# Two blocks of convolution-weight work moved, and expert outputs laid out per partition and loaded by two queues

## The chip, the cores and the metric

The kernel runs on one core of a Trainium2 chip. The metric is the device time of one execution in microseconds (us), lower is better. Five engines work side by side and meet at semaphores: PE (matrix products), DVE (VectorE), ACT (ScalarE), POOL (GpSimd) and SP, which only issues DMAs. 16 DMA engines move the data.

## The reference, cut to what matters

A network of two layers over x of 16 images, 64 channels, 28 x 28 pixels. Each layer has a convolution block and a mixture of experts over the 12,544 pixels ("tokens"), where each token goes to its best two experts.

```
x = x + conv_block0(layernorm_c(x))        # two 3x3 convolutions with binary weights:
                                           #   wb = sign(w - mean(w, axis=1)); three batch norms
t = tokens(x); t = t + ffn0(layernorm(t))  # 16 experts, top 2, weighted by the gates
x = x + conv1(layernorm_c(x))              # one 3x3 convolution, binary weights and inputs
t = tokens(x); t = t + ffn1(layernorm(t))  # 8 experts, top 2, hidden size 682
```

An expert layer's result for a token is the sum over its two choices k of gate(token, k) times the output of the chosen expert.

## The kernel before, in words

The images are held as X, 128 partitions (64 channels of the first eight images, 64 of the last eight) by 6272 columns. The work is written by hand for each engine, in order; an engine waits where the text says so, and what stands behind a wait on the same engine waits too.

**Start.** SP loads X in four pairs of DMAs, ACT the two 3x3 weights of layer 0 (into RSTG and CSTG, parts of RES). The first norm goes over 16 tiles of 392 columns. For each tile t the PE forms the channel mean (L687) into one of two banks, DVE subtracts it (`center(t)`, L1441), ACT squares the result (L1123), and the PE adds the squares up as the variance (L693). The PE's order is mean(t), var(t-2), mean(t+1), var(t-1); mean(t) waits for center(t-2). ACT takes a square root after the first eight variances, and again after the last. DVE's text begins with `conv_weights(0)` and `conv_weights(1)`, ahead of center(0): a reduction (L1418), a scaling (L1419), a subtraction into CTMP (L1421) and a copy back to RSTG or CSTG (L1423). ACT takes the signs from there (`conv_sign`): for the first weight behind the first square root, for the second behind the last.

**Experts.** Tokens are dispatched: POOL scatters each token's row to a DRAM buffer sorted by expert (L588, one indirect DMA per column of 128 tokens and choice). Each row carries a word that says to which row of the DRAM buffer `ybuf` its expert's output shall go; POOL makes these words once, as ROUTE (two iotas). Tiles of 256 slots (first layer, 113 tiles, ring of 8 buffers) or 512 slots (second, 56 tiles, ring of 4) go through the expert's matrices, and POOL scatters each tile's output rows of 256 bytes to `ybuf` with indirect DMAs of 128 rows (L611), two or four a tile. The buffers of a tile, the words (DIS) among them, are taken again by the tile one ring later, when the scatters have landed.

In `ybuf` the row of token column i (0 to 48), partition p and half s is `k*12544 + i*256 + p*2 + s`. So one partition's values of one column are 2 rows, 512 bytes in one run, and the next column's lie 64 KB further.

**Combine.** When all scatters have landed, SP loads choice 0 into A and choice 1 into B, in seven pieces each, A and B by turns (L522). The columns form 13 groups of four (the last has one); piece 0 is group 0 (256 KB a buffer), pieces 1 to 5 are two groups each (512 KB), piece 6 the last two (320 KB). DVE multiplies A by the gates (L2006), POOL multiplies B (L657), for every third group DVE adds B to A (L1997), the PE turns the sums (L1082) and DVE adds them to X (L1989). For the first expert layer this runs in chunks inside the second layer's routing: the first chunk needs groups 0 to 3, so pieces 0 to 2; the others come later. For the second it is the end of the kernel, and SP writes X out in four pairs as groups get done (L530).

Of the kernel before, what the change touches and what calls it, by code (L numbers as in the profile page):

```python
# [4 lines left out]
F32, F16, BF16 = mybir.dt.float32, mybir.dt.float16, mybir.dt.bfloat16  # L5
I32, U32 = mybir.dt.int32, mybir.dt.uint32
ACT = mybir.ActivationFunctionType
ALU = mybir.AluOpType
# [4 lines left out]
N, C, H, W = 16, 64, 28, 28  # L13
PIX = H * W
HALVES = 2
# [5 lines left out]
P = 128  # L21
TT = COLS // P
NTOK = TT * HALVES
TOKENS = N * PIX
TAPS = 9
# [3 lines left out]
TRASH = 40000  # L29
# [51 lines left out]
L0 = Layer("ffn0", 16, 128, 256, 8, 128, 4, 3, (), 0.0)  # L81
L1 = WideLayer("ffn1", 8, 682, 512, 4, 128, 1, 4, (1, 4), 1e-9)
# [13 lines left out]
def program(nc, x_in, d, out):  # L96
    ctx = ExitStack()
    with ctx:
# [5 lines left out]
        def sem(name):  # L104
            if name not in sems:
                sems[name] = ctx.enter_context(nc.semaphore(name))
            return sems[name]
# [3 lines left out]
        A = sb("A", [P, COLS])  # L111
        B = sb("B", [P, COLS])
        PAD = sb("PAD", [P, PER, H + 2, W + 2], BF16)
        ROWS = sb("ROWS", [P, NTOK, WORDS], I32)
        WSTK = sb("WSTK", [P, max(l.E * l.stk for l in LAYERS)], F16)
# [19 lines left out]
        ROUTE = sb("ROUTE", [P, TOPK, NTOK], I32)  # L135
# [45 lines left out]
        RSTG = RES[0:C, 0:TAPS * C]  # L181
# [2 lines left out]
        AB = [WSTK[:, 2048 + i * 2 * PIX:2048 + (i + 1) * 2 * PIX].bitcast(F32) for i in range(2)]  # L184
        ABV = WSTK[:, 8192:8192 + 2 * 4 * W].bitcast(F32)
        CMEAN = BNS[0:C, 0:TAPS]
        CTMP = WSTK[0:C, 10240:10240 + 2 * TAPS * C].bitcast(F32)

        NH = NCT // 2
        VROWS = HALVES * NH  # L190
# [210 lines left out]
            return LAYERS.index(l) * len(CHUNKS) + index + 1  # L401


        @block.sync
        def _(sp):
            for j in range(0, PER, 2):
# [21 lines left out]
            for l in LAYERS:  # L428
                t = l.tag
# [84 lines left out]
                    load(i, i % l.ring)  # L514


                for v in range(l.ring):
                    sp.wait_ge(sem(f"{t}_scattered{v}"), len(range(v, l.tiles, l.ring)) * l.QS * 16)
                for n, groups in enumerate(YPIECES):
                    a, b = groups[0][0], groups[-1][1]  # L520
                    for k, buf in enumerate((A, B)):
                        sp.dma_start(buf[:, a * P:b * P].rearrange("p (i r) -> p i r", i=b - a),  # L522
                                     ybuf[t][k * TOKENS + a * P * HALVES:k * TOKENS + b * P * HALVES, :]
                                     .rearrange("(i p s) c -> p i (s c)", p=P, s=HALVES))\
                            .then_inc(sem(f"y_loaded{n}"), 16)

            for j in range(0, PER, 2):
                sp.wait_ge(sem("ffn1_added"), added((j + 2) * PIX))
# [7 lines left out]
        def _(pool):  # L536
# [34 lines left out]
            link(pool.iota(EOT[:, :], pattern=[[1, EOT.shape[1]]], base=0, channel_multiplier=0))  # L571
            link(pool.tensor_copy(TILEF[:, :], EOT[:, :]))
            for k in range(TOPK):
                link(pool.iota(ROUTE[:, k, :], pattern=[[-P * HALVES, TT], [-1, HALVES]], base=TRASH - k * TOKENS,
                          channel_multiplier=-HALVES))

            for l in LAYERS:
                link(pool.memset(GW[l.tag][:, :], 0.0))
# [528 lines left out]
        def _(act):  # L1107
# [4 lines left out]
            def conv_sign(i):  # L1112
                act.wait_ge(sem("conv_centered"), i + 1)
                if i:
                    act.wait_ge(sem("conv_turned"), i)
                src = (RSTG if i == 0 else CSTG).rearrange("p (t o k) -> p t o k", t=TAPS, o=1)
                act.activation(CSG.rearrange("p (t s k) -> p t s k", t=TAPS, s=2),
                               src.to_broadcast([C, TAPS, 2, C]), ACT.Sign).then_inc(sem("conv_signs"), 1)

# [61 lines left out]
            def route(l):  # L1181
                t = l.tag
                g = 0
                for c, groups in enumerate(CHUNKS):
                    n = 2 * (groups[-1][1] - groups[0][0])
                    if l is L1:
                        norm2(c)
                    if l is L0:

                        for j in images(c):  # L1190
                            act.wait_ge(sem("x1_sum"), j + 1)
                            act.activation(B[:, j * PIX:(j + 1) * PIX], B[:, j * PIX:(j + 1) * PIX], ACT.Relu, bias=BNS[:, 9:10])\
                                .then_inc(sem("x1_relu"), 1)
                    for j, (a, b) in enumerate(groups):
                        act.wait_ge(sem("ln_centered"), counted(l, g + j))
                        act.activation(B[:, a * P:b * P], A[:, a * P:b * P], ACT.Square).then_inc(sem("ln_squared"), 1)
                    act.wait_ge(sem("ln_var"), counted(l, g + len(groups) - 1))
                    act.activation(STD[:, 0, 0:n], ps[5][:, n * l.E:n * (l.E + 1)], ACT.Sqrt, bias=EPS[:, 0:1])\
                        .then_inc(sem("ln_std"), 1)
                    for j, (a, b) in enumerate(groups):  # L1200

                        act.wait_ge(sem("ln_normed"), counted(l, g + j))
                        act.activation(ROWS[:, 2 * a:2 * b, 0:C // 2].bitcast(F16),
                                       NORMED[(g + j) % 2][:, 0:(b - a) * P].rearrange("p (n c) -> p n c", c=C),
                                       ACT.Copy, scale=TOKSCALE).then_inc(sem("ln_high"), 1)
                    g += len(groups)
                    act.wait_ge(sem("route_gap"), chunk_events(l, c))
                    act.activation(TOKV[:, 2, 0:n], TOKV[:, 2, 0:n], ACT.Exp).then_inc(sem(t + "_exp"), 1)
                    if l.eps_gate:
                        act.wait_ge(sem(t + "_shifted"), c + 1)  # L1210
                        act.activation(rview(3, l, n), rview(3, l, n), ACT.Exp).then_inc(sem(t + "_exp"), 1)
# [188 lines left out]
            route(L0)  # L1400
            prep(L0)
            experts(L0)
            route(L1)
            wide_prep()
            wide_experts()


        @block.vector
        def _(dve):
# [2 lines left out]

            def conv_weights(i):
                src = RSTG if i == 0 else CSTG
                dst = src
                dve.wait_ge(sem(f"conv_w{i}"), 16)
                w = src.rearrange("p (i t) -> p t i", t=TAPS)
                link(dve.tensor_reduce(CMEAN, w, AX.X, ALU.add))  # L1418
                link(dve.tensor_scalar(CMEAN, CMEAN, 1.0 / C, None, ALU.mult))  # L1419
                tmp = CTMP.rearrange("p (t i) -> p t i", t=TAPS)  # L1420
                link(dve.tensor_tensor(tmp, w, CMEAN.rearrange("p (t o) -> p t o", o=1).to_broadcast([C, TAPS, C]),  # L1421
                                       ALU.subtract))
                dve.tensor_copy(dst, CTMP).then_inc(sem("conv_centered"), 1)  # L1423

            def conv_copy(i):

# [5 lines left out]
                                    ps[7][half(s), :].bitcast(BF16)[:, 0:TAPS * C].rearrange("p (t o) -> p t o", t=TAPS))\  # L1432
                        .then_inc(sem("cw_copied"), 1)


            conv_weights(0)
            conv_weights(1)

            def center(t):
                dve.wait_ge(sem("norm_mean"), t + 1)  # L1440
                dve.tensor_tensor(A[:, col(t)], X[:, col(t)], ps[t % 2][:, 0:CT], ALU.subtract).then_inc(sem("norm_centered"), 1)  # L1441

            def rstd(h):
                dve.wait_ge(sem("norm_std"), h + 1)
                dve.reciprocal(RSTD[h][0:VROWS, :], RSTD[h][0:VROWS, :]).then_inc(sem("norm_rstd"), 1)
# [8 lines left out]

            for t in range(NH + LATER):
                center(t)
            rstd(0)
            for t in range(NH + LATER, NCT):
                center(t)
# [594 lines left out]
```

## Time and profile before

| | |
|---|---|
| median of three runs | 1580.45 us (1574.91 to 1583.52) |
| the profiled execution | 1582.78 us, span of its instructions 1581.0 us |
| busy share | PE 62%, DVE 61%, ACT 46%, POOL 68% |
| first norm and fold, up to convolution 0 | 0 to 72 us |
| handover between the expert layers | 737 to 795 us |
| combine and output at the end | 1541 to 1581 us |

Busy shares are means over stages with different limits. The span runs from the first to the last instruction. What a change in one stage is worth is read in that stage.

### The profile page before, as it was taken

What the parts mean: (1) busy time and instruction counts of PE and PEld (TensorE: products, weight loads), DVE (VectorE), ACT (ScalarE), POOL (GpSimd) and SP (SyncE); (2) the same over time, 40 slices, a digit from 0 to 9 for tenths busy, and PEclk for the clock granted to TensorE, in tenths of its full rate; (3) what the DMA queues carried; (4) which work ended last, traced back from release to release, by engine and by line L of the source; (5) the groups of instructions that cost most, each with busy time, mean ns of one, the idle gap of its engine ahead of it and who ended that gap; (6) DMA issues with size and microseconds to landing.
All of it is one profiled execution on the core that took longest, in us unless ns stands there. A gap on an engine that the chain in (4) does not pass through costs nothing.

```text
span 1581.0 us, 27347 instructions
## 1 busy us (share of the span) xinstructions
PE 973.6 (62%) x6672; PEld 603.1 (38%) x6673; DVE 965.2 (61%) x1717; ACT 720.3 (46%) x1165; POOL 1080.8 (68%) x1045
## 2 busy tenths in 40 slices
PE   6685333120076767772674542249999999999955
PEld 1243232120043334431353331145555555555535
DVE  5666756640054444442545654527989999999955
ACT  2231212130065555550222221267878888888840
POOL 5000677777657777776276777774888888888884
PEclk9898555555576555555787775559999999999988
DMA  4000000221122222223200003511222222222209
GB/s 91 4 0 0 21 26 24 49 69 30 29 63 68 63 64 64 63 56 92 72 24 22 25 26 66 122 46 33 58 54 51 58 55 55 58 57 57 59 17 244
DMA packets 178204, 84.42 MB, mean 53 GB/s; under 512 B 110671, under 2 KB 162956, under 8 KB 178157
## 3 DMA queue, kind: packets, MB, share of 16 engines
q1 hardware_dynamic: 150972, 57.43, 15.7%
q0 software_dynamic: 26944, 25.97, 5.3%
q10 hardware_dynamic: 240, 0.44, 0.1%
q8 instruction: 23, 0.38, 0.1%
q14 instruction: 25, 0.20, 0.0%
HBM read 30.07 MB, written 33.33 MB: 40 GB/s over the span
## 4 chain that ended last, share of the span: by engine, by line
POOL 43%; issue 30%; PE 11%; DVE 7%; DMA 4%; SPq 3%; POOLq 1%; ACT 1%; DVEq 0%; ACTq 0%
POOL rows_ffn L588 23%; POOL y_ffn L611 17%; PE bank L760 4%; POOL A L341 3%; DMA y_ffn<-A,DIS 2%; SPq L522 1%; PE bank L1082 1%; DMA B<-y_ffn 1%; PE bank L687 1%; PE bank L693 1%; PE bank L701 1%; PE bank L796 1%; SPq L486 1%; PE bank L814 0%; SPq L472 0%
## 5 line engine op out<-in xcount | busy, mean ns | idle before, releaser
L588 POOL DMA_INDIRECT rows_ffn<-ROWS,IDX x392 | 402.2, 1026 | 296.2 <-DVE IDX L1695 175.2
L611 POOL DMA_INDIRECT y_ffn<-A,DIS x450 | 485.5, 1079 | 136.6 <-issue 102.3
L923 PE MATMUL bank<-RINS,WSTK 128*128 128x512 f16 x1232 | 303.8, 382 | 29.3 <-DMA IDS<-rows_ffn 14.8
L1295 ACT ACTIVATE B<-bank,SCL 128x1024 f32<-128x1024 f32 x168 | 187.3, 1115 | 81.5 <-PE bank L923 81.4
L943 PE MATMUL bank<-FB,A 128*128 128x128 f16 (+1 forms) x2464 | 167.7, 221 | 17.9 <-POOL A L341 17.9
L943 PEld LDWEIGHTS bank<-FB,A 128*128 128x128 f16 (+1 forms) x2464 | 149.6, 99 | 70.0 <-POOL A L341 36.4
L1301 ACT ACTIVATE A<-B 128x1024 f16<-128x1024 f32 x168 | 175.9, 1047 | 0.8 <-DVE B L1895 0.8
L923 PEld LDWEIGHTS bank<-RINS,WSTK 128*128 x1232 | 114.4, 98 | 147.8 <-issue 61.0
L341 DVE TENSOR_TENSOR A<-B,A 128x512 f16<-128x512 f32 x168 | 166.5, 991 | 3.5
L1889 DVE SCALAR_TENSOR_TENSOR B<-bank,SCL,B 128x1024 f32<-128x1024 f32 x112 | 143.8, 1284 | 38.2 <-ACT B L1295 25.2
L341 POOL TENSOR_TENSOR A<-B,A 128x512 f16<-128x512 f32 x112 | 132.6, 1184 | 28.0 <-DVE A L341 26.7
L1009 PE MATMUL bank<-XS,WSTK 128*128 128x256 f16 x452 | 112.8, 400 | 50.0 <-DVE A L1948 47.1
L998 PE MATMUL bank<-ident,RINS 128*128 128x128 f16 x226 | 41.5, 284 | 123.9 <-DMA RINS<-rows_ffn 90.9
L1948 DVE SCALAR_TENSOR_TENSOR A<-bank,FB,A 128x256 f32<-128x256 f32 x113 | 54.6, 484 | 99.6 <-PE bank L1009 90.2
L1347 ACT ACTIVATE XS<-bank 128x256 f16<-128x256 f16 x113 | 43.4, 384 | 143.4 <-PE bank L998 142.0
L760 PE MATMUL bank<-PAD,CW 128*128 (+1 forms) x432 | 84.1, 360 | 13.5 <-DVE PAD L1490 7.2
L1931 DVE TENSOR_SCALAR DIS<-RINS 128x2 uint32<-128x2 int32 x113 | 19.3, 171 | 118.4 <-DMA y_ffn<-A,DIS 118.4
L1082 PE MATMUL bank<-ident,A 128*128 128x128 f32 x196 | 42.2, 334 | 75.9 <-DVE A L2006 30.7
L1009 PEld LDWEIGHTS bank<-XS,WSTK 128*128 x452 | 52.0, 116 | 85.8 <-issue 73.9
L998 PEld LDWEIGHTS bank<-ident,RINS 128*128 128x128 f16 x226 | 17.0, 108 | 167.6 <-issue 129.6
L1025 PE MATMUL bank<-FB,A 128*128 128x128 f16 x452 | 67.5, 300 | 5.1 <-DVE A L1937 5.0
L760 PEld LDWEIGHTS bank<-PAD,CW 128*128 128x128 bf16 x432 | 44.8, 104 | 54.1 <-issue 17.0
(255 smaller groups left out, 1560.4 us busy)
## 6 DMA issues: line engine op xcount, KB each, us to landing
FB<-RES SPq DMA_DIRECT2D x56, 192.0 KB
RINS<-rows_ffn SPq DMA_DIRECT2D x113, 65.0 KB
y_ffn<-A,DIS POOLq DMA_INDIRECT x450, 2.2
rows_ffn<-ROWS,IDX POOLq DMA_INDIRECT x392, 2.2
A<-y_ffn SPq DMA_DIRECT2D x10, 512.0 KB, 7.4
B<-y_ffn SPq DMA_DIRECT2D x10, 512.0 KB, 7.3
FB<-RES SPq DMA_DIRECT2D x113, 33.5 KB
X<-in_x SPq DMA_DIRECT2D x8, 392.0 KB, 9.4
```

The lines of the kernel that those rows point to most:

```text
L341: return eng.tensor_tensor(dst, HIDW[p][s, cols], high, ALU.subtract)
L588: pool.indirect_dma_start(scr[t], bass.IndirectOffsetOnAxis(ap=IDX[:, k, n:n + 1], axis=0), ROWS[:, n, :], None).then_inc(sem(f"{t}_dispat ...
L611: pool.indirect_dma_start(ybuf[t], bass.IndirectOffsetOnAxis(ap=DI[t][v][:, q:q + 1], axis=0), YG[t][v][:, q, :], None, bounds_check=TOPK ...
L760: m = pe.matmul(ps[bank + u][:, 0:CT], CW[i][:, t, :], PAD[:, bass.ds(j, 1), u * ROWSH + ky:u * ROWSH + ky + ROWSH, kx:kx + W] .rearrange( ...
L923: m = pe.matmul(duo[up_place(v, p, w)][:, h * l.S:(h + 1) * l.S], WSTK[:, bass.ds(e * l.stk + (2 * n + part) * P, P)], XSW[v], start=(part ...
L943: m = pe.matmul(ps[6 + v % 2][:, q * P:(q + 1) * P], part[p][0:r, at], w, start=(k == 0 and q == 0 and part is HHW), stop=last, skip_group ...
L998: m = pe.transpose(XT[u][:, q * P:(q + 1) * P], RIN[t][v][:, q, 0:C].bitcast(F16), ident16[:, :])
L1009: m = pe.matmul(ps[1 + 2 * w + parity(u, k)][0:l.sizes[k], 0:l.S], WSTK[:, bass.ds(e * l.stk + ((w * l.K + k) * 2 + part) * l.R, l.sizes[k])],
L1025: m = pe.matmul(ps[5 + u][:, q * P:(q + 1) * P], part[b][0:r, q * P:(q + 1) * P], w, start=(k == 0 and q == 0 and part is HH), stop=(k == ...
L1295: act.activation(SILW[b], duo[up_place(v, p, 0)], ACT.Silu, scale=SCL[:, 11:12]).then_inc(sem("silu"), 1)
L1301: act.activation(HHW[p], HIDW[p], ACT.Copy).then_inc(sem("hidden_high"), 1)
L1889: dve.scalar_tensor_tensor(HIDW[p], src, SCL[:, 12:13], SILW[b], ALU.mult, ALU.mult)\
```

## The change

`conv_weights(0)` and `conv_weights(1)` move from the head of DVE's text to behind center(3) and center(7). They no longer copy the result back: each weight has its own CTMP, and ACT takes the signs from there.

The row of a token in `ybuf` becomes `k*12544 + p*98 + 2*i + s`: the 98 rows of one partition follow one another, and a piece is one run per partition, 512 bytes for each of its columns, so 2 to 4 KB. ROUTE's iotas and the loads follow. The loads move into `fetch_outputs`: SP calls it for choice 0 and A, ACT for choice 1 and B, behind its part of each expert layer; both first wait for all scatters.

```
-        CTMP = WSTK[0:C, 10240:10240 + 2 * TAPS * C].bitcast(F32)
+        CTMP = [WSTK[0:C, 10240 + i * 2 * TAPS * C:10240 + (i + 1) * 2 * TAPS * C].bitcast(F32) for i in range(2)]
...
+        def fetch_outputs(eng, l, k, buf):
+
+            t = l.tag
+            for v in range(l.ring):
+                eng.wait_ge(sem(f"{t}_scattered{v}"), len(range(v, l.tiles, l.ring)) * l.QS * 16)
+            for n, groups in enumerate(YPIECES):
+                a, b = groups[0][0], groups[-1][1]
+                eng.dma_start(buf[:, a * P:b * P],
+                              ybuf[t][k * TOKENS:(k + 1) * TOKENS, :].rearrange("(p n) c -> p (n c)", p=P)[:, a * P:b * P])\
+                    .then_inc(sem(f"y_loaded{n}"), 16)
...
-                for v in range(l.ring):
-                    sp.wait_ge(sem(f"{t}_scattered{v}"), len(range(v, l.tiles, l.ring)) * l.QS * 16)
-                for n, groups in enumerate(YPIECES):
-                    a, b = groups[0][0], groups[-1][1]
-                    for k, buf in enumerate((A, B)):
-                        sp.dma_start(buf[:, a * P:b * P].rearrange("p (i r) -> p i r", i=b - a),
-                                     ybuf[t][k * TOKENS + a * P * HALVES:k * TOKENS + b * P * HALVES, :]
-                                     .rearrange("(i p s) c -> p i (s c)", p=P, s=HALVES))\
-                            .then_inc(sem(f"y_loaded{n}"), 16)
+                fetch_outputs(sp, l, 0, A)
...
-                link(pool.iota(ROUTE[:, k, :], pattern=[[-P * HALVES, TT], [-1, HALVES]], base=TRASH - k * TOKENS,
-                          channel_multiplier=-HALVES))
+                link(pool.iota(ROUTE[:, k, :], pattern=[[-HALVES, TT], [-1, HALVES]], base=TRASH - k * TOKENS,
+                          channel_multiplier=-NTOK))
...
-                src = (RSTG if i == 0 else CSTG).rearrange("p (t o k) -> p t o k", t=TAPS, o=1)
+                src = CTMP[i].rearrange("p (t o k) -> p t o k", t=TAPS, o=1)
...
             experts(L0)
+            fetch_outputs(act, L0, 1, B)
             route(L1)
             wide_prep()
             wide_experts()
+            fetch_outputs(act, L1, 1, B)
...
-                tmp = CTMP.rearrange("p (t i) -> p t i", t=TAPS)
-                link(dve.tensor_tensor(tmp, w, CMEAN.rearrange("p (t o) -> p t o", o=1).to_broadcast([C, TAPS, C]),
-                                       ALU.subtract))
-                dve.tensor_copy(dst, CTMP).then_inc(sem("conv_centered"), 1)
+                dve.tensor_tensor(CTMP[i].rearrange("p (t i) -> p t i", t=TAPS), w,
+                                  CMEAN.rearrange("p (t o) -> p t o", o=1).to_broadcast([C, TAPS, C]),
+                                  ALU.subtract).then_inc(sem("conv_centered"), 1)
...
-            conv_weights(0)
-            conv_weights(1)
-
...
             for t in range(NH + LATER):
                 center(t)
+                if t in (3, 7):
+                    conv_weights(t // 4)
```

## Rows read from the trace of the kernel before

**Rows 1.** The page, the chain that ended last, shares by engine.
```profile
POOL 43%; issue 30%; PE 11%; DVE 7%; DMA 4%; SPq 3%; POOLq 1%; ACT 1%; DVEq 0%; ACTq 0%
```
**Rows 2.** Timeline, 0 to 30 us: start, duration, engine, line, operation, [idle before <-releaser].
```profile
6.26 6.10 POOL L555 MEMSET PAD<- 128x7200 bf16 x1 [0.15 <-POOL EPS L553]
...
6.57 6.09 DVE L1423 COPY RES<-WSTK 64x576 f32<-64x576 f32 x1
...
8.30 2.95 PE L687 MATMUL bank<-X,ones_mean 128*128 128x392 f32 x4 [8.30 <-DMA X<-in_x]
...
12.59 1.15 DVE L1418 TENSOR_REDUCE BNS<-RES 64x9 f32<-64x576 f32 x1
...
14.04 1.17 DVE L1421 TENSOR_TENSOR WSTK<-RES,BNS 64x576 f32<-64x576 f32 x1
...
15.61 1.02 DVE L1441 TENSOR_TENSOR A<-X,bank 128x392 f32<-128x392 f32 x2
...
16.21 1.68 PE L687 MATMUL bank<-X,ones_mean 128*128 128x392 f32 x2 [4.96 <-DVE A L1441]
...
21.89 0.93 PE L687 MATMUL bank<-X,ones_mean 128*128 128x392 f32 x2
...
23.51 0.93 PE L687 MATMUL bank<-X,ones_mean 128*128 128x392 f32 x2
```
**Rows 3.** Windows at the start: busy us by engine, granted PE clock, DMA share, GB/s.
```profile
16.00:22.00 6.00, 5.79 (x9) 1.38 (x10) 1.75 (x4) 1.94 (x4) 4.83 (x17) 0.55 0.53 78
22.00:30.00 8.00, 8.00 (x21) 1.95 (x21) 2.81 (x5) 2.29 (x5) 3.24 (x4) 1.00 0.04 5
```
**Rows 4.** Timeline of the handover, 728 to 800 us.
```profile
738.90 0.62 SPq L522 DMA_DIRECT2D B<-y_ffn  x1
...
749.05 0.69 DVE L2006 TENSOR_TENSOR A<-A,GATES 128x512 f32<-128x512 f32 x1 [1.49 <-DMA B<-y_ffn]
...
756.59 2.50 ACT L1150 ACTIVATE B<-A 128x392 f32<-128x392 f32 x4 [37.93 <-DVE A L1480]
```
**Rows 5.** Timeline of the end, 1530 to 1582 us.
```profile
1543.95 2.69 SPq L522 DMA_DIRECT2D A<-y_ffn  x1
...
1550.23 2.14 DVE L2006 TENSOR_TENSOR A<-A,GATES 128x512 f32<-128x512 f32 x2 [3.90 <-DMA B<-y_ffn]
...
1553.77 0.69 DVE L2006 TENSOR_TENSOR A<-A,GATES 128x512 f32<-128x512 f32 x1 [1.41 <-DMA B<-y_ffn]
...
1565.10 0.69 DVE L2006 TENSOR_TENSOR A<-A,GATES 128x512 f32<-128x512 f32 x1 [0.51 <-DMA B<-y_ffn]
```
**Rows 6.** Windows while X, the first expert weights, and y are loaded.
```profile
8.00:12.00 4.00, 2.95 (x4) 1.18 (x4) 4.00 (x1) 0.00 (x0) 4.00 (x1) 1.00 1.04 218
...
745.00:749.00 4.00, 3.72 (x20) 3.46 (x20) 2.14 (x2) 0.00 (x0) 3.00 (x2) 0.56 1.20 291
...
316.00:318.00 2.00, 0.66 (x6) 0.66 (x7) 0.00 (x0) 0.00 (x0) 1.64 (x2) 0.50 1.31 221
```
**Rows 7.** DMA, GB/s in 40 equal slices, of 1543 to 1553 and 1562 to 1581.
```profile
GB/s 119 102 332 318 315 342 346 283 211 229 213 199 203 221 258 324 324 328 320 320 289 334 305 299 305 303 277 231 272 309 301 307 307 295 295 281 283 283 307 297
...
GB/s 291 291 289 289 291 296 306 379 352 365 350 211 53 13 0 224 211 198 198 258 317 231 53 0 224 198 211 185 264 304 258 264 310 291 238 291 218 112 13 0
```
**Rows 8.** Instructions by line, first expert layer up to 505 us: scatters, words.
```profile
L611 POOL DMA_INDIRECT y_ffn<-A,DIS x46: 984/984/1218, 444.5 to 503.1; - x46
...
L1931 DVE TENSOR_SCALAR DIS<-RINS x31: 155/168/335, 438.7 to 505.4; 128x2 uint32<-128x2 int32 x31
```
**Rows 9.** Instructions on DIS, second expert layer up to 1210 us.
```profile
L611 POOL DMA_INDIRECT y_ffn<-A,DIS x57: 972/994/1797, 1092.7 to 1209.1; - x57
L1307 ACT ACTIVATE DIS<-IDS x17: 192/193/195, 1075.2 to 1204.9; 128x4 uint32<-128x4 int32 x17
```
**Rows 10.** The page, DMA issues: median us to landing.
```profile
y_ffn<-A,DIS POOLq DMA_INDIRECT x450, 2.2
rows_ffn<-ROWS,IDX POOLq DMA_INDIRECT x392, 2.2
```

More of the change, by code:

```diff
@@ L1414, in conv_weights @@
                 src = RSTG if i == 0 else CSTG
-                dst = src
                 dve.wait_ge(sem(f"conv_w{i}"), 16)
```

## Prediction

> **What bounds the kernel now.** I read the chain that ended last first, because it says which engine a saving must shorten. POOL holds 43% of it [rows 1]: the indirect transfers of the two dispatches and the scatters of the first expert layer, one after the other. The change alters no instruction count there. It touches three other places, so I read the timeline at each.
>
> At the start, look for what the PE waits for. It forms the first two column means from 8.30 to 11.25, then stands still for 4.96 us until DVE centers the first tile at 15.61 [rows 2]. DVE is late because it works on the convolution weights, and of that 6.09 us is one copy of 64x576 numbers. It runs for exactly as long as POOL's clearing of PAD (6.26 to 12.36) lies beside it; the same copy for the second weight fits into the 0.40 us between 15.21 (14.04 + 1.17) and 15.61. After the pause the PE's pairs (a mean and a variance product) are slow: two from 16.21 to 21.89, 2.84 each, then 1.62; the granted clock is 0.55 in that stretch and 1.00 behind it [rows 2, 3]. The two levels are 1.2 and 2.4 GHz.
>
> At the handover from the first expert layer to the second, look for what the last needed DVE step waits for. Column group 3 (the last that the first chunk needs) is gated at 749.05, when piece 2 of A and B has landed [rows 4]. At the end of the kernel the same loads feed the combine, and DVE waits for them three times once it has begun: 3.90, 1.41 and 0.51 us [rows 5]. In between the DMA engines are full at about 291 GB/s, in pieces of 512 bytes [rows 6].
>
> **The change, part by part.**
>
> *Weights of layer 0.* Both copies go (6.09 and at most 0.40 us) and the rest moves behind centers 3 and 7. Center 0 is then free to start when its mean is there. The two means take 2.95 us, so mean 0 is done at about 9.8; the first two centers took 1.02, so center 0 ends by some 10.4, before the PE is done with mean 1 at 11.25 [rows 2]. The pause goes whole: 4.96 us. The PE then works on without a gap. What the clock does then no row shows. Two pairs at the low level took 21.89 - 16.21 = 5.68 us, at the high one they would take 2 x 1.62 = 3.24, so the bounds of this term are 0 and 2.4. The PE will then have been busy since 8.30 and not have stood still, which speaks against 0; the first two means are themselves slow (1.48 each), which speaks against 2.4. I take the middle, 1.2. Against this stand the two moved blocks: each is 15.21 - 12.59 = 2.62 us of DVE. The banks are two deep, and once center t may start, the PE still has a variance, a mean and a variance to do (3 x 0.8 = 2.4 us) before it needs that center's result. A block between two centers makes the next one late by 0.56 + 2.62 - 1.62 = 1.6, and with its own 0.56 that is inside 2.4. So it costs about nothing; I put 0.2 each for queueing. If that cover is gone it costs 1.6 each. First term: 4.96 + 1.2 - 0.4 = 5.8 us, bounds 4.96 - 3.2 = 1.8 and 4.96 + 2.4 = 7.4.
>
> ACT reads the first centered weights in `conv_sign(0)`, which stands behind the square root of all eight variances of the first half, and so behind center 7: they are there by then, and that costs nothing. The second buffer lies in free space and makes nobody wait. The later stages up to the first expert layer are started by data and move with the start.
>
> In its new place the subtraction, which has two SBUF inputs, meets POOL's short operations that read SBUF. The Trainium skill (SBUF — State Buffer, Who interferes with whom) says that such an instruction waits for such a POOL instruction and that the 2-port copy is shut out too; no row here shows it for this subtraction, and by it an estimate of a few tenths would come off the gain.
>
> *Rows of one partition in one run.* The two iotas stay two, and the scatter's count and its 256-byte rows stay; only addresses change. Each load goes from 512-byte pieces to 2 to 4 KB per partition, 128 pieces a load. The rate of such pieces into 128 partitions is not in the trace. The nearest rows: 291 GB/s for 512-byte pieces; 218 and 221 GB/s for X (3136 bytes) and the first expert weights (512 bytes), both into 64 partitions, so there the size of the piece made no difference and the half set of partitions is what they share [rows 6]; 318 to 346 in the first slices of the end's loads, before a dip to 199 that lies where SP's fifth issue takes 2.69 us; and 306 to 379 where the last loads run beside stores of 3136 bytes [rows 5, 7]. I take 350, which the engines reach, with bounds 218 and 379.
>
> Handover: pieces 0 to 2 of both buffers are 2.5 MB of 1024 KB, 2.62 MB. At 291 that is 9.0 us, at 350 7.5: 1.5 us. Bounds: at 218 it is 12.0, a loss of 3.0; at 379 6.9, a gain of 2.1. DVE, POOL and PE behind it move by as much, since piece 1 comes earlier too.
>
> End: DVE starts on groups 1 and 2 when piece 1 is there (1.57 MB: 5.4 us at 291, 4.5 at 350: 0.9, and 0.6 for the dip, some 1.5 us at 210 in place of 350, which lies in just this stretch). Of the later waits of 1.41 and 0.51 I take 0.5 and 0.5. From there DVE's own work is the bound, so faster loads buy no more. Sum 2.5 us; bounds -5 (at 218 the 6.42 MB of the loads take 29.4 in place of 22.1 us, of which some 2 us are slack) and 4.0 (all three waits gone but the arrival itself).
>
> *ACT issues half the loads.* Seven issues a layer; an issue that isn't held up took 0.62 [rows 4], so 4.4 us. ACT is idle there for 37.93 us until 756.59, and at the end it has nothing left; behind its wait for the scatters only those squares are queued. Cost nothing, at most 4.4 if ACT were needed. The Trainium skill (DMA: Bandwidth & Descriptors, Issuing engines are not separate DMA queues) says that all queues share the same 16 engines and that a second issuer saves issue time only. The full engines in [rows 6] agree. The same page (iDMA fabric, the load stream of 4 KiB rows) has 408.7 GB/s; by that estimate handover and end together would give some 1.8 us more than my 350.
>
> **Sum.** 5.8 + 1.5 + 2.5 = 9.8 us. The profiled execution took 1582.78 with a span of 1581.0; it goes to 1573.0. It lies 2.3 above the median of the three runs (1580.45), so the median goes to **1570.7 us**, 0.62% less.
>
> **Rivals.**
> 1. *The loads gain nothing*: 512 bytes were already enough, and the engines stay at 291. For it: the engines are full now, and X's larger pieces ran no faster than the weights' small ones. Against: 379 beside stores. Left are the start and some 0.6 us for the dip: 1580.45 - 6.4 = 1574.0.
> 2. *Large pieces run like X*, at 218. For it: X is the only load of such pieces. Against: the 64 partitions. 1580.45 - 5.8 + 3.0 + 5.0 = 1582.7.
> 3. *Slower (the other side): scatters land late.* A tile's rows now lie 25,088 bytes apart from partition to partition, over 3.2 MB. In the first expert layer this can't hurt soon: POOL had started 46 scatters (tile 22 of 0 to 112) when DVE wrote the destination words of tile 30, so the outputs of some five tiles wait in POOL's queue [rows 8]. The second has a ring of four: ACT writes the words of tile 16 at 1204.9, for which the 52nd scatter must have landed; 57 started from 1092.7 to 1209.1, 2.08 us each, so the 52nd at about 1198.7, and with 2.2 us to landing some 4 us are left [rows 9]. Above a landing of some 6 us each further us would cost 56 tiles / 4 = 14 us. Landing at 7.2: 1570.7 + 1.2 x 14 = 1587. Against: the dispatch scatters already go to places spread over all experts, and land in the same median 2.2 us [rows 10].
> 4. *The start gains little*: the moved blocks stall the PE by their full 1.6 each and the clock stays low. 1.8 in place of 5.8: 1574.7.
>
> **How the numbers follow.** About 0.5% (8 us) is what a measurement of this kernel tells from no change. Forecast 0.64; rival 1 0.19; rival 2 0.07; rival 3 0.04; rival 4 0.06. The forecast's own range, with rates of 320 to 379 and the clock's bounds, is 1567 to 1573. For 8 in 10 it must reach over rivals 1 and 4, plus the 2 to 3 us by which the three runs differ: 1563 to 1577. Faster than 1572.5 is most of the forecast (0.55) and a quarter of rivals 1 and 4 (0.06): 0.61. Slower than 1588 is only part of rivals 2 and 3: 0.05. The rest is 0.34.
>
> **What would show it.** In the new profile: the first center at about 10 and no PE pause after 11.25; both weight blocks of about 2.6 us between centers with the PE hardly waiting; the stages behind it some 5.8 us earlier. Loads of y in 2 to 4 KB pieces at 350 GB/s or so, no issue above 1 us on SP or ACT; group 3 gated some 7.3 us earlier in total (5.8 + 1.5); at the end no wait of DVE for a load after the second. Scatters still landing in about 2.2 us. I am wrong if the PE pauses behind centers 3 and 7, if the loads stay at 291 or below, or if the expert stages change length.

## The result, and the profile of the changed kernel

The changed kernel takes 1565.82 us (median of 5 runs, 1563.23 to 1568.4) against 1578.15 us for the kernel before (median of 5, 1574.91 to 1583.52): a ratio of 0.9914, 95% interval 0.9892 to 0.9937. A second measurement beside other experiments gave 0.9916 (0.9896 to 0.9936). The forecast was 1570.7 us, a ratio of 0.9938. The time lies inside the range of 1563 to 1577, and 1.2 us below the forecast's own range of 1567 to 1573. Of the 4.9 us between forecast and measurement 2.3 come from the kernel before, which took 1578.15 here and not the 1580.45 that the sum started from; the rest is that the change gave 12.3 us in place of 9.8.

The two profiled executions lie 18.1 us apart in span (1581.0 and 1562.9), more than the medians do. So single executions were compared stage by stage, and the same stages were read in eleven more kernels.

The chain that ended last (the page) has the shares it had, to one point [rows 1]:
```profile
POOL 43%; issue 31%; PE 10%; DVE 7%; DMA 4%; SPq 2%; ACT 1%; POOLq 1%; ACTq 0%; DVEq 0%
```

**Start.** The timeline of the changed kernel, 0 to 30 us: start, duration, engine, line, operation, count, [idle before <- what ended it].
```profile
6.24 6.10 POOL L559 MEMSET PAD<- 128x7200 bf16 x1 [0.15 <-POOL EPS L557]
...
8.66 4.26 PE L691 MATMUL bank<-X,ones_mean 128*128 128x392 f32 x6 [8.66 <-DMA X<-in_x]
...
10.35 0.56 DVE L1442 TENSOR_TENSOR A<-X,bank 128x392 f32<-128x392 f32 x1 [10.35 <-PE bank L691]
...
13.93 0.93 PE L691 MATMUL bank<-X,ones_mean 128*128 128x392 f32 x2
...
15.38 1.18 DVE L1423 TENSOR_REDUCE BNS<-RES 64x9 f32<-64x576 f32 x1
...
15.55 0.93 PE L691 MATMUL bank<-X,ones_mean 128*128 128x392 f32 x2
...
16.59 0.17 DVE L1424 TENSOR_SCALAR BNS<-BNS 64x9 f32<-64x9 f32 x1
16.79 1.18 DVE L1425 TENSOR_TENSOR WSTK<-RES,BNS 64x576 f32<-64x576 f32 x1
...
21.64 3.29 POOL L584 MEMSET CW<- 128x1152 bf16 x3
...
23.06 0.77 DVE L1424 TENSOR_SCALAR BNS<-BNS 64x9 f32<-64x9 f32 x1
...
25.57 0.93 PE L691 MATMUL bank<-X,ones_mean 128*128 128x392 f32 x2 [0.24 <-DVE A L1442]
```
The first center starts at 10.35, not 15.61 [rows 2], and the PE's pause of 4.96 us is gone. The fifth mean starts at 15.55 where it started at 21.89, and from 13.93 the pairs of products run at 1.62 us each, with a granted clock of 1.00 from 13.93 to 22.00. The moved blocks take 2.59 us (15.38 to 17.97) and 3.20 us; the second is longer because its scaling step takes 0.77 in place of 0.17 while POOL clears CW. Only behind it does the PE wait, 0.24 us.

**Loads.** Windows over the loads of y in the first layer of the changed kernel: stretch, length, busy us of PE, PEld, DVE, ACT and POOL, granted clock, DMA share, GB/s.
```profile
736.00:740.00 4.00, 3.42 (x16) 3.45 (x17) 2.47 (x3) 0.00 (x0) 2.31 (x2) 0.50 1.02 418
740.00:744.00 4.00, 3.55 (x29) 3.36 (x29) 3.74 (x5) 0.00 (x0) 4.00 (x4) 0.93 1.04 414
```
In 40 slices of 730 to 752 us, GB/s:
```profile
GB/s 1 0 0 104 115 331 384 458 387 454 387 447 402 432 425 410 432 402 432 402 387 439 387 432 425 395 380 425 397 404 389 390 354 59 28 23 5 0 0 0
```
The rate is 414 to 418 where it was 291 [rows 6], it climbs there without the dip of [rows 7] (that one is at the end of the kernel before), and neither issuer is held up: in the timeline (730 to 800 us) each needs some 3.7 us for its seven loads, 0.53 each.
```profile
730.85 3.65 SPq L411 DMA_DIRECT2D A<-y_ffn  x7
730.86 3.72 ACTq L411 DMA_DIRECT2D B<-y_ffn  x7
...
740.21 1.03 DVE L2009 TENSOR_TENSOR A<-A,GATES 128x512 f32<-128x512 f32 x1 [0.42 <-DMA B<-y_ffn]
...
749.03 3.40 POOL L661 TENSOR_TENSOR B<-B,GATES 128x512 f32<-128x512 f32 x4 [0.37 <-DMA B<-y_ffn]
...
752.53 1.16 DVE L1490 SCALAR_TENSOR_TENSOR A<-B,PRM,A 128x392 f32<-128x392 f32 x2 [2.50 <-ACT B L1159]
...
754.36 6.29 PE L764 MATMUL bank<-PAD,CW 128*128 128x392 bf16 x36 [0.16 <-DVE PAD L1493]
...
779.55 1.01 POOL L592 DMA_INDIRECT rows_ffn<-ROWS,IDX  x1 [27.11 <-DVE IDX L1698]
```
Group 3 is gated at 740.21 where it was 749.05 [rows 4]. What follows is the part that no term of the forecast held. POOL's last four gates end at 752.43, before DVE compares the first image for the second conv at 752.53. In the kernel before they lie beside it (timeline, 728 to 800 us):
```profile
760.49 4.38 POOL L657 TENSOR_TENSOR B<-B,GATES 128x512 f32<-128x512 f32 x4 [2.18 <-DMA B<-y_ffn]
761.03 2.25 DVE L1487 SCALAR_TENSOR_TENSOR A<-B,PRM,A 128x392 f32<-128x392 f32 x2 [2.50 <-ACT B L1155]
...
764.67 8.34 PE L760 MATMUL bank<-PAD,CW 128*128 128x392 bf16 x36 [1.56 <-DVE PAD L1490]
...
792.66 1.01 POOL L588 DMA_INDIRECT rows_ffn<-ROWS,IDX  x1 [27.80 <-DVE IDX L1695]
```
The pair of compares took 2.25 us there and takes 1.16 now; the PE waited 1.56 us for it and waits 0.16. So a lead of 8.84 us at group 3 (749.05 to 740.21) has become 13.11 us at the first dispatch of the second layer (792.66 to 779.55).

**End.** The timeline of the changed kernel, 1524 to 1563 us.
```profile
1532.95 2.14 DVE L2009 TENSOR_TENSOR A<-A,GATES 128x512 f32<-128x512 f32 x2 [2.32 <-DMA B<-y_ffn]
...
1535.52 1.02 DVE L2009 TENSOR_TENSOR A<-A,GATES 128x512 f32<-128x512 f32 x1 [0.43 <-DMA B<-y_ffn]
```
DVE's waits for loads of 3.90, 1.41 and 0.51 us [rows 5] are now 2.32, 0.43 and none. From the first issue of a load to the end it takes 36.89 us (1526.01 to 1562.9); it was 39.22 (1541.78 to 1581.0). The second expert layer kept its length, 477.1 us in both from its first transposes (1064.67 before, 1048.92 after) to the first load of y, and the scatters still land in 2.2 us, as in [rows 10] (the page, DMA issues):
```profile
y_ffn<-A,DIS POOLq DMA_INDIRECT x450, 2.2
```

### The profile page after: what moved, and what is told of

The parts are those of the page before. It is cut to its first block, busy times and chain, and to the rows that moved or that the text cites. A ratio compares the mean times of both kernels' runs of the same rounds, so it can differ in the third digit from the quotient of the medians.

```text
span 1562.9 us, 27351 instructions
## 1 busy us (share of the span) xinstructions
PE 961.0 (61%) x6672; PEld 595.5 (38%) x6673; DVE 956.9 (61%) x1715; ACT 718.7 (46%) x1165; POOL 1076.5 (69%) x1045
## 4 chain that ended last, share of the span: by engine, by line
POOL 43%; issue 31%; PE 10%; DVE 7%; DMA 4%; SPq 2%; ACT 1%; POOLq 1%; ACTq 0%; DVEq 0%
POOL rows_ffn L592 23%; POOL y_ffn L615 16%; PE bank L764 4%; POOL A L341 3%; DMA y_ffn<-A,DIS 3%; DMA B<-y_ffn 1%; PE bank L1086 1%; PE bank L691 1%; SPq L498 1%; PE bank L697 1%; SPq L484 1%; PE bank L800 1%; SPq L494 1%; PE bank L927 0%; PE bank L705 0%
## 5 line engine op out<-in xcount | busy, mean ns | idle before, releaser
L341 POOL TENSOR_TENSOR A<-B,A 128x512 f16<-128x512 f32 x112 | 132.3, 1181 | 28.1 <-DVE A L341 26.7
L1951 DVE SCALAR_TENSOR_TENSOR A<-bank,FB,A 128x256 f32<-128x256 f32 x113 | 54.6, 483 | 98.4 <-PE bank L1013 89.0
L764 PE MATMUL bank<-PAD,CW 128*128 (+1 forms) x432 | 80.4, 350 | 12.3 <-ACT PAD L1172 6.3
L831 PE MATMUL bank<-FB,before 128*128 128x352 bf16 (+3 forms) x10 | 3.8, 377 | 99.9 <-DVE FB L1674 99.9
```

The source lines that it names most:

```text
L341: return eng.tensor_tensor(dst, HIDW[p][s, cols], high, ALU.subtract)
L764: m = pe.matmul(ps[bank + u][:, 0:CT], CW[i][:, t, :], PAD[:, bass.ds(j, 1), u * ROWSH + ky:u * ROWSH + ky + ROWSH, kx:kx + W] .rearrange( ...
```

## Experiments

All ratios are to the kernel before, measured beside it on the same chip, with their 95% interval. After the twelve runs one table can be made from the timelines of all kernels. "Start" is when POOL's first dispatch of the first layer begins. The next three columns count from the first issue of a load of y in the first layer: to the gating of group 3, to the first conv of the second layer's first chunk, and to the first dispatch of that layer. "End" goes from the first issue in the second layer to the end of the span. All are in us, of one execution each. The same kernel profiled twice (changed and e9) differs by 2.1 in the start and 1.2 in the dispatch, so single differences of that size mean little.

| kernel | weights | loads | start | group 3 | conv | dispatch | end |
|---|---|---|---|---|---|---|---|
| before | head | SP, 512 B | 164.1 | 11.68 | 27.30 | 55.29 | 39.22 |
| e1 | moved | SP, 512 B | 158.2 | 12.12 | 27.96 | 55.94 | 39.33 |
| e6 | head, no copy | SP, 512 B | 161.8 | 12.10 | 27.42 | 52.73 | 40.19 |
| e11 | moved, copy | SP, 512 B | 159.5 | 11.99 | 28.14 | 53.80 | 38.96 |
| e12 | head, PAD later | SP, 512 B | 157.0 | 12.00 | 27.45 | 55.43 | 39.29 |
| e4 | head | SP, 512 B, gates held | 163.2 | 11.88 | 25.69 | 52.26 | 38.88 |
| e3 | head | SP and ACT, 512 B | 164.0 | 13.04 | 29.91 | 55.10 | 40.41 |
| e2 | head | SP, 2-4 KB | 165.3 | 10.77 | 25.42 | 52.00 | 38.60 |
| e8 | moved | SP, 2-4 KB | 155.8 | 11.51 | 25.96 | 52.30 | 38.56 |
| changed | moved | SP and ACT, 2-4 KB | 159.6 | 9.36 | 23.51 | 48.70 | 36.89 |
| e9 (changed again) | moved | same | 157.4 | 9.03 | 23.18 | 49.85 | 36.72 |
| e5 | moved | same, gates beside | 156.6 | 9.25 | 25.24 | 50.53 | 36.67 |
| e7 | moved | same, two adds | 156.8 | 9.25 | 24.51 | 49.70 | 35.62 |
| e10 | moved | same, two adds at the end | 159.6 | 9.23 | 23.68 | 48.86 | 34.81 |

**The weights alone**: all edits of the change but those of the loads and of `ROUTE`.
```
-            conv_weights(0)
-            conv_weights(1)
...
             for t in range(NH + LATER):
                 center(t)
+                if t in (3, 7):
+                    conv_weights(t // 4)
```

> The kernel before with the change of the conv weights alone (no copy, two buffers, blocks behind centers 3 and 7); loads of y as before. The forecast's start term: the PE's pause of 4.96 us is gone, the first center lies at about 10.4, the second half of the norm runs at the full clock, and the first expert layer starts 5 to 6 us earlier; in all -5.8 us, a ratio of about 0.9963 (bounds 1.8 to 7.4 us: 0.9989 to 0.9953). Rival 4 (the moved blocks stall the PE, the clock stays low): -1.8 us, 0.9989. Third possibility, from the trace after, where the lead fell from 6.1 to 4.5 us in the conv stage: a lower clock there takes back about 1.5 us for good, -4.3 us, 0.9973.

Measured: 0.9954 (0.9936 to 0.9972), 7 us. The first of the three stands. The lead lost in one conv stage was no cost of the change: here the first dispatch is 5.9 us earlier than in the kernel before.

**The new layout alone**, all loads from SP. The numbering in ROUTE changes as in the whole change; the lines below show the loads.
```
-  sp.dma_start(buf[:, a * P:b * P].rearrange("p (i r) -> p i r", i=b - a), ...
+  sp.dma_start(buf[:, a * P:b * P],
+               ybuf[t][k * TOKENS:(k + 1) * TOKENS, :].rearrange("(p n) c -> p (n c)", p=P)[:, a * P:b * P])
```


> The kernel before with the new layout of y alone: one run per partition, but SP issues the loads of both buffers in the old order; weights as before. Theory from the two traces: the pieces of 2 to 4 KB set the rate, so about 410 GB/s with SP alone too; group 3 is gated some 2.3 us earlier than without, POOL's gating no longer lies beside DVE's compare steps in the first chunk, which gives another 2 to 5 us up to the first dispatch of the second layer, and the end gives 2.3: in all -6.5 to -10 us, a ratio of 0.9937 to 0.9959. Rival, the two load terms as predicted and nothing behind them: -4.0 us, 0.9975. Rival: one issuer is held up (issues of 2 to 3 us), the rate stays near 300 GB/s and the gain under 2 us, above 0.9987.

Measured: 0.9977 (0.996 to 0.9995), 3.6 us: less than my theory, and near the sum of the first rival, though not made up of its parts. The plateau is there, but ahead of it the rate falls (windows from 736 us, columns as above):
```profile
736.00:737.50 1.50, 0.00 (x0) 0.00 (x0) 0.00 (x0) 0.00 (x0) 0.00 (x0) 0.50 1.03 339
737.50:740.00 2.50, 0.39 (x2) 0.42 (x3) 1.57 (x1) 0.00 (x0) 1.05 (x1) 0.50 0.81 241
740.00:744.00 4.00, 3.37 (x16) 3.08 (x16) 1.72 (x2) 0.00 (x0) 1.68 (x2) 0.50 1.02 392
```
In the dip the DMA engines are only 81% busy. Six loads had been issued by 737.06, and the longest later issue takes 1.36 us, from 737.71, inside the dip; which of the two holds up the other is not shown. Group 3 gains only 0.9 us on the kernel before and the end 0.6. Against the mean of the five kernels with the old loads (before, e1, e6, e11, e12) group 3 comes 1.2 us earlier, and the conv gains 1.0 more, since POOL's last gates are over at 756.90 and the compares, from 757.95, take 1.16 us.

**The second issuer alone**, pieces of 512 bytes.
```
+            fetch_outputs(act, L0, 1, B)
...
+                eng.dma_start(buf[:, a * P:b * P].rearrange("p (i r) -> p i r", i=b - a),
+                              ybuf[t][k * TOKENS + a * P * HALVES:k * TOKENS + b * P * HALVES, :]
+                              .rearrange("(i p s) c -> p i (s c)", p=P, s=HALVES))\
```

> The kernel before with ACT issuing the loads of the second buffer and nothing else: pieces of 512 bytes, weights as before. Theory: the 16 engines, not the issuer, set the rate: it stays at about 291 GB/s and only the dip at SP's fifth issue goes, -0.6 us, a ratio of 0.9990 to 1.0000. Rival: a second queue is what lifted the rate, so 350 GB/s or more here too and -4 to -6 us, 0.9962 to 0.9975.

Measured: 1.0012 (0.9996 to 1.0028), no gain. GB/s in 40 slices of 735 to 762 us:
```profile
GB/s 0 0 56 128 244 328 345 313 292 291 291 291 291 291 289 291 290 291 291 288 291 291 290 289 303 291 300 292 291 291 290 289 291 290 291 187 57 21 10 0
```
The dip is gone, the plateau is 291 as with one issuer, and both issuers are held up (14.86 and 18.18 us for seven loads). Group 3 comes 1 us later than with SP alone (13.04 against 11.7 to 12.1): it may be that with two full queues the later pieces take a share of the engines from those needed first; that was not tested.

**POOL's last gates held back**, in the kernel before.
```
+  if l is L0 and n == 5:
+      pool.wait_ge(sem("conv2_signed"), images(0).stop)
```


> The kernel before with one wait more: in the first layer's combine POOL gates the last four groups (9 to 12) only when the first chunk's two images have been compared, so its gating no longer lies beside DVE's compare steps. Theory (POOL's gating slows DVE's steps with two SBUF inputs, the PE then waits and its clock falls): the first two compares take about 1.2 us in place of 2.25, the PE's conv starts some 1.8 us earlier and runs in 6.3 to 7 us in place of 8.34, and the first dispatch of the second layer starts 1.8 to 4.6 us earlier: a ratio of 0.9971 to 0.9989. Rival (the difference behind the handover was only the clock of one execution): the compares get faster but the time stays within 1 us. Other side: the held gates come late for the second chunk and it gets slower by 1 to 3 us.

Measured: 0.9992 (0.9973 to 1.001). Timeline, 735 to 790 us:
```profile
759.83 1.16 DVE L1489 SCALAR_TENSOR_TENSOR A<-B,PRM,A 128x392 f32<-128x392 f32 x2 [2.50 <-ACT B L1157]
...
761.65 7.67 PE L762 MATMUL bank<-PAD,CW 128*128 128x392 bf16 x36
...
763.74 3.41 POOL L659 TENSOR_TENSOR B<-B,GATES 128x512 f32<-128x512 f32 x4 [6.67 <-DVE PAD L1492]
```
The compares are back at 1.16 us and the conv starts 1.6 to 2.5 us earlier than in the five kernels without the hold. The products themselves took 7.67 us and not the 6.3 to 7 I expected. The time is 1.3 us shorter, which its interval doesn't tell from nothing: the mechanism is shown by the profile, its worth in the whole is not.

**The overlap put back**, in the changed kernel.
```
+  if l is L0 and n == 5:
+      pool.wait_ge(sem("norm_std"), 3)
```

> The changed kernel with one wait more: in the first layer's combine POOL gates groups 9 to 12 only when ACT has written the first deviation of the second norm, so that its gating lies beside DVE's compare steps again, as it did before the change. One look. Theory (POOL's gating holds up DVE's steps with two SBUF inputs): the first two compares go from 1.16 to 2 us or more, the first conv of the chunk waits 1 us or more for DVE, and the stretch from the first issue of a load of y to the first dispatch of the second layer goes from 48.7 to 50 to 53 us. Rival (only the clock differed): compares stay at 1.16 us and the stretch stays within 0.5 us of 48.7.

Measured, in one execution (timeline, 728 to 790 us):
```profile
751.17 1.95 DVE L1492 SCALAR_TENSOR_TENSOR A<-B,PRM,A 128x392 f32<-128x392 f32 x2 [2.50 <-ACT B L1161]
751.29 4.75 POOL L663 TENSOR_TENSOR B<-B,GATES 128x512 f32<-128x512 f32 x4 [4.53 <-ACT B L1161]
...
754.51 6.39 PE L766 MATMUL bank<-PAD,CW 128*128 128x392 bf16 x36 [1.68 <-DVE PAD L1495]
```
The compares take 1.95 us, the PE waits 1.68, and the conv starts at 25.24, against 23.46 in the mean of changed, e9 and e10: 1.8 us, with the loads as fast as ever. The rival falls by the compares and the conv. The stretch to the dispatch, 50.53, would not decide alone, since the changed kernel itself reaches 49.85 in e9.

**The copies taken out, the weights left at the head.**
```
                 dve.wait_ge(sem(f"conv_w{i}"), 16)
+                if i:
+                    dve.wait_ge(sem("conv_centered"), i)
...
-                dve.tensor_copy(dst, CTMP).then_inc(sem("conv_centered"), 1)
+                                  ALU.subtract).then_inc(sem("conv_centered"), 1)
```

> The kernel before with the two copies taken out and the weights still centered at the head of DVE's program (second buffer as in the change; the second block waits until the first is subtracted). Loads of y as before. Theory (the copy beside POOL's clearing of PAD is the whole cost): the two blocks end by about 9.4, the first center starts at 9.8 to 10.4, and the gain is that of the weights alone, 5 to 7 us, a ratio of 0.9954 to 0.9968: the move behind centers 3 and 7 buys nothing more. Rival (the clearing of PAD holds up other DVE steps too): the second subtraction ends with the clearing at 12.4, the first center lies at about 12.5 and the gain is 2.5 to 4 us, 0.9975 to 0.9984.

Measured: 0.9997 (0.9985 to 1.0009). My theory fell. The rival's cause stands, with another step than it named; its gain of 2.5 to 4 us does not. Timeline, 0 to 18 us:
```profile
6.24 6.10 POOL L555 MEMSET PAD<- 128x7200 bf16 x1 [0.15 <-POOL EPS L553]
6.63 1.17 DVE L1419 TENSOR_REDUCE BNS<-RES 64x9 f32<-64x576 f32 x1
7.83 4.53 DVE L1420 TENSOR_SCALAR BNS<-BNS 64x9 f32<-64x9 f32 x1
...
13.49 1.01 DVE L1441 TENSOR_TENSOR A<-X,bank 128x392 f32<-128x392 f32 x2
14.09 1.68 PE L687 MATMUL bank<-X,ones_mean 128*128 128x392 f32 x2 [2.84 <-DVE A L1441]
```
With the copy out of the way, the next step of its kind is caught: the scaling of 9 numbers per partition, 0.17 us in the changed kernel's first block and 0.20 in the second block of e12 below, lasts until POOL has cleared PAD (12.34). The PE still pauses 2.84 us, so 2.1 of the 4.96 are won in the profile; in time the interval goes from a gain of 2.4 us to a loss of 1.4, which neither shows that nor excludes it.

**Both blocks moved, the copies kept.**
```
+                if t in (3, 7):
+                    conv_weights(t // 4)
...
+                dve.tensor_copy(dst, CTMP[i]).then_inc(sem("conv_centered"), 1)
```

> The kernel before with both weight blocks moved behind centers 3 and 7, the copies kept. Loads of y as before. Theory (what cost 6.09 us was not the copy but that it lay beside POOL's clearing of PAD): the first center starts at about 9.8 to 10.4, the first copy takes about 0.45 us behind center 3, the second may be held until POOL's clearing of CW ends at about 25; the PE waits 0.5 to 3 us in all for centers 4 and 8, and the gain is 3 to 6.5 us, a ratio of 0.9958 to 0.9981. Rival (the copies were the cost): less than 1 us is gained, 0.9994 or more.

Measured: 0.9967 (0.9951 to 0.9982). The copies take 0.46 and 0.45 us there, and behind the second the PE waits 0.62 us (timeline, 0 to 32 us):
```profile
26.13 0.93 PE L687 MATMUL bank<-X,ones_mean 128*128 128x392 f32 x2 [0.62 <-DVE A L1438]
```
The gain is 5.2 us where it was 7 without the copies, and the two intervals overlap.

**One line of POOL moved**, in the kernel before.
```
-            link(pool.memset(PAD[:, :, :, :], 0.0))
             link(pool.memset(ZEROS[:, :], 0))
...
+            link(pool.memset(PAD[:, :, :, :], 0.0))
             for l in LAYERS:
                 link(pool.memset(GW[l.tag][:, :], 0.0))
```


> The kernel before with one line of POOL moved: it clears PAD behind the destination numbers instead of ahead of the identity matrix. DVE's program, the copies and the loads of y are as before. Theory (the clearing holds up DVE's copy and its small scaling step): both weight blocks end by 9.8, the copies take about 0.45 us each, the first center starts at 9.8 to 10.4 and the gain is that of the weights alone, 5 to 7 us, a ratio of 0.9954 to 0.9968. Rival: the clearing now holds up something else on DVE between 15 and 25, or PAD comes late for the first conv, and less than 2 us is gained, 0.9987 or more.

Measured: 0.9956 (0.994 to 0.9973), what the whole edit of the weights gives. DVE's program is untouched here, and its copies take (timeline, 0 to 30 us):
```profile
7.04 0.53 DVE L1423 COPY RES<-WSTK 64x576 f32<-64x576 f32 x1
10.13 0.46 DVE L1423 COPY RES<-WSTK 64x576 f32<-64x576 f32 x1
10.51 0.54 DVE L1441 TENSOR_TENSOR A<-X,bank 128x392 f32<-128x392 f32 x1
```

**SP issues everything**, else as changed.
```
-            fetch_outputs(act, L0, 1, B)
...
+                    for k, buf in enumerate((A, B)):
+                        sp.dma_start(buf[:, a * P:b * P],
```

> The changed kernel with SP issuing the loads of both buffers, in the old order A, B, A, B; layout and weights as changed. Theory from the looks at the layout alone and at the second issuer alone: the pieces set the plateau of about 410 GB/s, but with one issuer the rate dips to 140 to 260 GB/s for some 3 us after the first loads; group 3 is gated 1.4 us later and the end is 1.7 us longer than in the changed kernel: +3 us, a ratio to the kernel before of 0.993 where the change has 0.991. Rival, as forecast (the issuer costs and buys next to nothing): 0.991, and the end within 0.6 us of 36.9.

Measured: 0.9941 (0.9921 to 0.996), against 0.9914 and 0.9916 with ACT. The intervals overlap, so the time alone doesn't decide; the stages do: group 3 at 11.51 in place of 9.0 to 9.4 (2.1 to 2.5 us later, where theory had 1.4), the end 38.56 in place of 36.7 to 36.9, as theory said.

**Fewer adds on DVE** in the changed kernel, first in both layers, then in the second alone, and the changed kernel beside the latter.
```
-        JOIN, ADDLAG = 3, 3
+        JOIN, ADDLAG = 5, 3
```
```
+        JOIN, ADDLAG = (3, 5), 3
...
+            n = JOIN[LAYERS.index(l)]
+            return g % n == n - 1
```

> The changed kernel, where DVE adds the two buffers before the transpose for two of the 13 groups of a combine (4 and 9) in place of four (2, 5, 8, 11); the PE sums the others. Theory (at the end DVE is the bound since the loads are fast): two adds of 1.53 us less on DVE against two times 0.9 us more on the PE give about 2 us at the end, and the add of group 2 leaves the path to group 3 in the first chunk, about 1 us: in all -2 to -3.5 us against the changed kernel, a ratio to the kernel before of 0.989 to 0.990 where the change has 0.991. Rival: the PE, with 11 groups of 1.8 us, becomes the bound and nothing is gained, 0.991 to 0.993.

> The changed kernel, where DVE adds the two buffers ahead of the transpose for groups 4 and 9 in the second layer's combine (two in place of four), and for groups 2, 5, 8 and 11 as before in the first's. From the look with two adds in both layers: the end goes from 36.8 to 35.6 us, and the handover keeps its 48.7 us (with two adds there it was 49.7). In all -1.2 us against the changed kernel, a ratio lower by 0.0008: faster in the profile's last stage, not to be told in time. Rival: the PE is the bound at the end, and it stays at 36.8.

> The changed kernel as it is, to stand beside the others of this set. Theory: the start gives 5.3 us, the handover 3 to 6.7, the end 2.3; a ratio of 0.991 (0.989 to 0.994) as in its first measurement, the first center at about 10.4, 48.7 +- 1 us from the first issue of a load of y to the first dispatch of the second layer, 36.9 +- 0.3 us at the end. Rival: the 18 us between the two first profiles held and the ratio is below 0.989.

Measured: 0.9912 (0.9896 to 0.9928) and 0.9915 (0.9896 to 0.9935), beside 0.9916 for the changed kernel itself. With fewer adds in both layers the end is 1.2 us shorter, and the first conv comes 1 us later where I expected it earlier. In the second alone the end is 34.81 us, 2 us shorter. The work of the end is the same in these two kernels, so 0.8 us there is the difference of two executions. In time neither can be told from the changed kernel; the 2 to 3.5 us expected of the first did not come.

## Why the forecast held, and where it was off

**Start, forecast 5.8 us (bounds 1.8 to 7.4).** Right in its size: the first center at 10.35, no pause, the moved blocks nearly free. The start column gives 157.7 (mean of the seven kernels with moved blocks and no copy) against 164.2 (mean of the four with the old head): 6.4 us; the measured time says 7 (e1). The clock gave a little more than the 1.2 I took: the fifth mean starts 6.3 us earlier though the first starts 0.36 later, and 4.96 of that is the pause; the granted clock is 1.00 there where it was 0.55 [rows 3]. One step of it was not what I took it for: the removal of the copies. They did not need to go; they and the small scaling step only had to be away from the clearing of PAD, as e6, e11 and e12 show, and removed in their old place they gave 2.1 us of pause in the profile and nothing that can be told in time.

**Handover, forecast 1.5 us (bounds -3.0 to 2.1).** This is the term that was mis-sized, beyond its bounds: from the first issue to the first dispatch it takes 54.6 us in the five kernels with the old loads and 49.1 in the three with the new (changed, e9, e10), 5.5 us. Three things make it up.
- Group 3 comes 2.8 us earlier (11.98 to 9.21), not 1.5. The rate was 350 in my sum and is 414 to 418. The figure that the prediction cites from the Trainium skill (DMA: Bandwidth & Descriptors, iDMA fabric), 408.7 GB/s, was nearer than my row. And I credited the second issuer with nothing here, though a dip like that of [rows 7] lies at the handover of seven of the eight kernels with SP alone (down to 164 to 227 GB/s for a quarter of a microsecond; 266 in the profile of the kernel before) and in none with ACT.
- "DVE, POOL and PE behind it move by as much" failed. POOL's last gates moved out from beside the compares: the conv gains 4.2 us (27.65 to 23.46), 1.4 more than group 3; e4 and e5 show the step by itself at 1.6 to 2.5 and 1.8 us.
- The rest, 1.3 us, lies between the conv and the dispatch, and nothing shows that it belongs to the change: that stretch takes 25.2 to 26.7 us in the three new kernels and 25.3 to 28.0 in the five old ones. The 36 products of the conv take 6.29 us in the changed kernel and 7.75 in e9, which is the same kernel; 8.34 before and 6.29 in e6. Where they take long, the granted clock was 0.50 (the level of 1.2 GHz) in their first part (764.67 to 768.89 before, 752.42 to 755.00 in e9), and 1.00 throughout in the changed kernel and e6. In the 3.9 us ahead of them the PE was busy for 1.8 us in the changed kernel and 1.9 in e9, so what decides it is open.

**End, forecast 2.5 us.** Right in its sum: 2.5 (39.3, the mean of the six with 512-byte pieces from SP, to 36.8, the mean of changed, e9 and e5). The parts were not. DVE's three waits fell by 1.6, 1.0 and 0.5 us, where I took 1.5, 0.5 and 0.5, and the end by 2.3 between the two profiles, so not all of that reached the last instruction. DVE is the bound from there, as forecast: it is busy all of the 10 us from 1536.01. And large pieces alone give 0.7 (e2, e8), less than the 1.3 by which the six differ among themselves, and the second issuer the other 1.8, where I had them at 1.9 and 0.6. That the two errors cancel is luck.

**ACT's issues cost nothing:** right. That the second issuer buys next to nothing was wrong. The rule quoted from the Trainium skill (DMA: Bandwidth & Descriptors, Issuing engines are not separate DMA queues), that it saves issue time only, agrees with e3 and its 291 GB/s for small pieces; with large ones the measurement differs. Six issues from SP take 2.7 us (734.35 to 737.06 in e2), three on each of two engines 1.6 at 0.53 each; that saves 1.1 us, and ahead of group 3 the gain is 1.4 to 2.5. What makes the dip is open.

**Rivals.** 1 (291 stays) and 2 (218) fell with the rate; 3 (late scatters) with the landing of 2.2 us; 4 with e1. The sum of the three measured stages, 6.4 + 5.5 + 2.5 = 14.4 us, lies above the 12.3 us between the medians, inside the 9.9 to 17 us of the ratio's interval. In the two stretches between, from a layer's first dispatch to its first load of y, the mean is 572.4 and 747.1 us in the seven kernels with the old order of rows and 571.9 and 747.6 in the seven with the new: no gain or loss there. The first two profiles differ by 4.65 us in these stretches and by 13.45 in the three others, which makes their 18.1; over all kernels the two stretches vary by 4.5 and 6.6 us.

## What to carry to other kernels

Ask of a slow DVE step first what POOL does beside it: moving one clearing on POOL was worth as much as rewriting the step. When loads get faster, follow the work they feed on the other engines past the point that waited, since it moves too and may stop colliding with the critical path. And measure a second issuer together with the size of the pieces; either alone gave under a third of the end's gain, or none. A total can come out right while its parts are wrong, as at the end here, so look at each part.

## What the hardware showed beyond that

- How long a DVE step is held is not told by its size: 9 numbers per partition took 4.53 us beside POOL's clearing, while the reduction of 576 beside the same clearing took 1.17 and the subtraction beside the clearing of CW 1.18. The Trainium skill (SBUF — State Buffer, Who interferes with whom) says that copies and scalar steps can take the pair of ports shared with POOL, and that a reduction never contends; these rows agree.
- A compare with two SBUF inputs goes from 0.58 to between 1 and 1.4 us beside POOL's gating, which reads SBUF (e1, e3, e5). By the same section of the Trainium skill a second SBUF input contends with a POOL step that reads, not with one that only writes; the subtraction's 1.18 us agrees.
- From HBM into 128 partitions one core loaded 291 GB/s in pieces of 512 bytes and, with two issuers, 414 to 418 in pieces of 2 to 4 KB (373 to 419 behind the dip with one, e2 and e8). The order of rows changes the length of the pieces and the way they lie in DRAM at once, and no run parts the two.
